# A two-layer graph network on one Trainium2 core: layer 1's edges packed into 196 gathered tiles a chunk, and sort rings of four groups

**Profile.** One profiled execution on the slowest core, in us unless ns is written; L12 is line 12 of the kernel. 1 busy time (PEld: TensorE's weight loads), 2 busy tenths in 40 slices (PEclk: granted clock), 3 DMA queues, 4 the chain that ended last, 5 costly groups with the idle time before them and its releaser, 6 DMA issues.

```text
span 1435.9 us, 25703 instructions
## 1 busy us (share of the span) xinstructions
PE 1093.0 (76%) x5255; PEld 761.2 (53%) x5255; DVE 1012.6 (71%) x3454; ACT 791.9 (55%) x2226; POOL 961.0 (67%) x967
## 2 busy tenths in 40 slices
PE   3578867777778758889899996776767678778875
PEld 3467746555567646767677773444444333333332
DVE  8899588888888896867776757666666454445453
ACT  4899757777878356777777536666666000000000
POOL 0687567766767776566566507777777777777773
PEclk9799979999999989999999998999899675666565
DMA  4011143333333534555565753333333733333336
GB/s 133 2 28 32 40 151 103 94 87 88 95 90 98 98 90 136 158 156 168 162 181 155 147 158 98 105 106 104 106 104 105 90 119 106 103 106 106 104 113 133
DMA packets 85462, 156.30 MB, mean 109 GB/s; under 512 B 18726, under 2 KB 57220, under 8 KB 85380
## 3 DMA queue, kind: packets, MB, share of 16 engines
q0 software_dynamic: 44640, 115.56, 31.7%
q1 hardware_dynamic: 40740, 39.77, 8.3%
HBM read 122.19 MB, written 32.99 MB: 108 GB/s over the span
## 4 chain that ended last, share of the span: by engine, by line
POOL 26%; PE 25%; DVE 16%; issue 15%; ACT 10%; DMA 4%; DVEq 2%; POOLq 1%; ACTq 0%; SPq 0%
POOL rows L375 26%; PE bank L1069 10%; ACT oh_f L415 8%; PE bank L1193 7%; PE bank L1060 6%; DVE x_sb L753 3%; DVE oh_m L738 3%; DVE oh_t L703 2%; DVE oh_p L693 2%; DMA rows<-table,idx_ring 2%; DMA x_sb<-in_x_dram 1%; DVE scan L586 1%; DVEq L745 1%; DVE oh_f L698 1%; PE bank L1041 1%
## 5 line engine op out<-in xcount | busy, mean ns | idle before, releaser
L375 POOL DMA_INDIRECT rows<-table,idx_ring x880 | 856.6, 973 | 391.3 <-issue 252.4
L1069 PE MATMUL bank<-rows,oh_m 128*128 128x256 f32 x1760 | 669.4, 476 | 270.4 <-DVE x_sb L753 120.7
L1069 PEld LDWEIGHTS bank<-rows,oh_m 128*128 128x128 f32 x1760 | 329.6, 223 | 482.6 <-DVE oh_m L741 171.1
L753 DVE TENSOR_TENSOR x_sb<-x_sb,bank 128x256 f32 x880 | 362.8, 412 | 9.1 <-PE bank L1069 8.1
L1060 PE MATMUL bank<-oh_t,oh_f 125*128 125x220 bf16 x2425 | 344.8, 268 | 16.4 <-ACT oh_f L415 12.4
L415 ACT ACTIVATE oh_f<-oh_p,ew_part 125x128 bf16<-125x128 f16 x850 | 324.2, 686 | 44.4 <-DVE oh_p L693 41.5
L1060 PEld LDWEIGHTS bank<-oh_t,oh_f 125*128 125x128 f16 (+1 forms) x2425 | 262.4, 120 | 106.4 <-ACT oh_f L415 20.3
L415 ACT ACTIVATE oh_f<-oh_p,hi 125x128 f16<-125x128 f16 x400 | 269.8, 674 | 43.4 <-DVE oh_p L693 41.5
L448 ACT ACTIVATE idx_ring<-idx 128x4 int32 (+1 forms) x220 | 50.5, 233 | 436.9 <-PE bank L1069 421.4
L703 DVE TENSOR_SCALAR oh_t<-iota_t,pos_t 125x220 bf16<-125x220 f16 x725 | 216.8, 306 | 79.7 <-PE bank L1069 78.7
L415 ACT ACTIVATE oh_f<-oh_p,lo 125x128 f16<-125x128 f16 x400 | 271.1, 678 | 0.0
(11 more groups left out here) (157 smaller groups left out, 619.9 us busy)
## 6 DMA issues: line engine op xcount, KB each, us to landing
table<-stage SPq DMA_DIRECT2D x100, 256.0 KB, 2.8
rows<-table,idx_ring POOLq DMA_INDIRECT x880, 2.8
table<-stage SPq DMA_DIRECT2D x25, 128.0 KB
x_sb<-in_x_dram SPq DMA_DIRECT2D x1, 3072.0 KB
out_dram<-x_sb SPq DMA_DIRECT2D x4, 640.0 KB
w_sb<-in_L_gnn_weight_dram SPq DMA_DIRECT2D x2, 1024.0 KB, 6.6
scattered<-pay,place POOLq DMA_INDIRECT x75
out_dram<-x_sb SPq DMA_DIRECT2D x1, 512.0 KB
```

Of the source, the lines that this page charges most:

```text
L375: pool.indirect_dma_start(out=rows[:, u, :], out_offset=None, in_=tables[s // CH][:, :], in_offset=bass.IndirectOffsetOnAxis(ap=idx_ring[: ...
L753: V.tensor_tensor(acc[:, ds(off, D)], acc[:, ds(off, D)], message_bank(u), ALU.add).then_inc(s_acc, 1)
L1069: TE.matmul(message_bank(u), oh_m[:, u % OR, :], rows[:, u, :], start=True, stop=True).then_inc(s_msg, 1)
```

**Timings so far.**

| what | us |
|---|---|
| median of three runs | 1430.05 (1425.68 to 1442.0) |
| the profiled execution | 1437.78 |
| its span, first to last instruction | 1435.9 |
| POOL busy | 961.0 |
| PE busy | 1093.0 |
| DVE busy | 1012.6 |
| ACT busy | 791.9 |

**Task.**

```python
h = maximum(layernorm(x), 0)                        # layer 0
x = x + segment_sum((h @ W0)[src] * weight[:, None], dst) + b0
h = maximum(layernorm(x), 0)                        # layer 1
xt = einsum('ni,rio->rno', h, W1)                   # 8 relations
x = x + maximum(segment_sum(xt[type, dst], src) + b1, 0)
```

**Change tried.** Layer 1 only: a chunk's edges are packed without gaps into TG = 196 tiles (25,000 edges need 195.3), so a block may begin and end inside a tile. There are still 220 steps a chunk: one for every pair of a tile and a block that it touches, at most 196 + 24. A step multiplies the step's one-hot with the tile's rows, so a tile at a boundary is multiplied twice. Blocks are put in order of size, the last (53 nodes) at the end, so that a bound on the tile of every step (`NEED`) and on the end of every block (`ENDED`) is known beforehand. The tile's ring slot is read by PE into a register from `slot_off`, four steps per load. The decoded indices come by steps; PE turns them and multiplies with `at_tile` to have them by tiles (`turn_index`, `tile_index`).

POOL gathers straight from `idx` (no `idx_ring`) into a ring of 32 slots (`rows1`) that lies where W1 was; both chunks' 392 gathers are written out, and POOL waits before a group of four for the step that could last use the old tiles (the tile's number + 24). PE's phases 2 and 3 and DVE's phase 3 are written out too. Every block's output goes out by itself, in order of size.

All layers: rings of FR = 4 groups for every chunk (20 tile one-hots), and PE takes columns BEHIND = 8 products late for chunk 1, 3 for chunks 2 and 3, running over from group to group, with the close in the last group. The rings of chunks 0 and 1 lie where W1 will be, so W1 is loaded when chunk 1 is sorted (`s_sorted` >= 2).

```diff
-    FR = 2
+    FR = 4
...
-    PELAG = 3
+    BEHIND = (0, 8, 3, 3)
...
+    TG = -(-EP * CC // P)
+    RR = 32
+    BEGIN = [EP * CC * k // (NB - 1) for k in range(NB)]
+    NEED = [t - min(k for k in range(NB) if k == NB - 1 or t - k <= BEGIN[k + 1] // P) for t in range(T)]
+    ENDED = [BEGIN[k + 1] // P + k + 1 for k in range(NB - 1)] + [T]
...
+        rows1 = sb_over("w1_hi", "rows1", [P, RR, D], f32)
...
-            return (oh_p0, oh_f0, SR0) if s == 0 else (oh_p, oh_f, SR)
+            return (oh_p0, oh_f0) if s < CH else (oh_p, oh_f)
...
-            sp.wait_ge(s_sorted, 1)
+            sp.wait_ge(s_sorted, CH)
...
+            for k in range(NB - 1):
+                _, (row,) = nc.values_load_multi_w_load_instructions(
+                    done_row[0:1, k:k + 1], engines=[mybir.EngineType.SP], min_val=0, max_val=(NB - 2) * P,
...
+                sp.wait_ge(s_final, k + 1)
+                sp.dma_start(out[ds(row, P), :], done_block(k)).then_inc(s_out, 16)
...
+            for s in range(CH, NS):
+                pool.wait_ge(s_index, s + 1)
+                for t in range(TG):
+                    g = (s - CH) * TG + t
+                    if t % RF == 0:
+                        if g + RF > RR:
+                            m, before_t = divmod(g + RF - 1 - RR, TG)
+                            pool.wait_ge(s_msg, (CH + m) * T + min(T - 1, before_t + NB - 1) + 1)
+                        pool.nop(nofuse=True)
+                    pool.indirect_dma_start(
+                        out=rows1[:, g % RR, :], out_offset=None, in_=table1[:, :],
+                        in_offset=bass.IndirectOffsetOnAxis(ap=idx[s % 2][:, t:t + 1], axis=0),
+                    ).then_inc(s_rows[g % RR], 16)
...
-                    block_offsets(s)
-                if u == 8:
-                    tile_counts(s)
-                if u == 13:
-                    ended_blocks(s)
+                    order_keys(s)
+                if u == 12:
+                    begin_blocks(s)
                 if u == 18:
-                    tile_offsets(s)
+                    step_tiles(s)
...
-                dve.wait_ge(s_sortfree, c + (SR0 - columns + G + col0(s)))
+                dve.wait_ge(s_sortfree, c + (G + col0(s)))
...
+            def turn_index(s):
+                dve.wait_ge(s_idxturned, s - CH + 1)
+                for h in range(2):
+                    last = V.tensor_copy(idx_T[0:steps_of(h), h, :], index_steps(h))
+                last.then_inc(s_idxT, 1)
+
+            def tile_index(s):
+                dve.wait_ge(s_idxtile, s - CH + 1)
+                V.tensor_copy(idx[s % 2][:, 0:TG], index_tiles).then_inc(s_index, 1)
...
-                    if u == 5:
-                        decode_index(m + 1)
-                    if u == 8:
-                        decode_local(m + 1)
+                    if m + 1 < CH:
+                        if u == BEHIND[m + 1] + 3:
+                            decode_index(m + 1)
+                        if u == BEHIND[m + 1] + 5:
+                            decode_local(m + 1)
+                    else:
+                        if u == BEHIND[m + 1] + 2:
+                            decode_index(m + 1)
+                        if u == 9:
+                            turn_index(m + 1)
+                        if u == 11:
+                            decode_local(m + 1)
+                        if u == 13:
+                            tile_index(m + 1)
...
+            def step_message(m, t, slot):
+                u = t % U
+                pe.wait_ge(s_ohm, t + 1 + m * T)
+                if t == 0 or NEED[t] > NEED[t - 1]:
+                    g = (m - CH) * TG + NEED[t]
+                    pe.wait_ge(s_rows[g % RR], 16 * (g // RR + 1))
+                if u % 2 == 0:
+                    pe.wait_ge(s_acc, t + 3 - RING + m * T)
+                TE.matmul(message_bank(u), oh_m[:, u % OR, :], rows1_flat[:, ds(slot, D)],
+                          start=True, stop=True).then_inc(s_msg, 1)
...
-                    message(m, i, u, first)
-                    if sort and u >= PELAG:
-                        column_of(u - PELAG)
+                    if m < CH:
+                        message(m, i, u, first)
+                    else:
+                        if u % LAG == 0:
+                            got = slots(m, i * U + u)
+                        step_message(m, i * U + u, got[u % LAG])
+                    if sort:
+                        lag = BEHIND[m + 1]
+                        if (not first if u < lag else not last):
+                            j = (u - lag) % U
+                            sort_column(m + 1, i * U + (u - lag), j, j // G, j % G)
+                        if last and u == lag - 1:
+                            sort_edges(m + 1, "close")
-                if sort:
-                    for j in range(U - PELAG, U):
-                        column_of(j)
```

More of the change, by code:

```diff
@@ L285, in gnn_kernel @@
         s_idx = sem("s_idx")
+        s_idxstep = sem("s_idxstep")
+        s_idxturned = sem("s_idxturned")
+        s_idxT = sem("s_idxT")
+        s_idxtile = sem("s_idxtile")
+        s_rows = [sem(f"s_rows{u}") for u in range(RR)]
         s_gather = [sem(f"s_gather{u}") for u in range(U)]
@@ L531, in _ @@
             phase(2)
-            phase(3)
         @block.vector
@@ L977, in _ @@
             phase(2)
+            agg_flat = agg1[:, :, :].rearrange("p b d -> p (b d)")
             def output(t):
-                for b in range(NB):
-                    if DONE[b] == t:
-                        if t == T:
-                            dve.wait_ge(s_acc, NS * T + 1)
-                        V.scalar_tensor_tensor(x1_sb[:, b, :], agg1[:, b, :], 0.0, x1_sb[:, b, :],
-                                               ALU.max, ALU.add).then_inc(s_final, 1)
-            def early_outputs():
-                for t in range(DONE[0], (TI - 1) * U - LAG + 1):
-                    output(t)
-            phase(3, early_outputs, output)
-            last_sums(3, output)
+                if t not in ENDED:
+                    return
+                k = ENDED.index(t)
+                dve.wait_ge(s_acc, (NS - 1) * T + t + 1)
+                if k < NB - 1:
+                    _, (off,) = nc.values_load_multi_w_load_instructions(
+                        done_off[0:1, k:k + 1], engines=[mybir.EngineType.DVE], min_val=0, max_val=(NB - 1) * D,
+                        skip_runtime_bounds_check_because="done_off holds block numbers times D")
+                    got, own = agg_flat[:, ds(off, D)], x1_flat[:, ds(off, D)]
+                else:
+                    got, own = agg1[:, k, :], x1_sb[:, k, :]
+                V.scalar_tensor_tensor(done_block(k), got, 0.0, own, ALU.max, ALU.add).then_inc(s_final, 1)
+            for i in range(TI):
+                message_group(NS - 1, i, first=i == 0, last=i == TI - 1, summed=output)
+            last_sums(NS - 1, output)
         @block.tensor
@@ L1115, in phase @@
                     group(m, i, sort=sort, side=(lambda i, u: sums(m + 2, i, u)) if rank else None)
-                if sort:
-                    sort_edges(m + 1, "close")
-                group(m, TI - 1, side=(lambda i, u: late_sums(m + 2, u)) if rank else None)
+                group(m, TI - 1, last=True, sort=sort, side=(lambda i, u: late_sums(m + 2, u)) if rank else None)
                 if rank:
@@ L1210, in side @@
                         late_sums(CH + 1, u)
+                        turns(CH, u)
                 if i == SI - 2:
                     open_places(CH + 1)
-                if i == TI - 1:
-                    sort_edges(CH, "close")
-                group(1, i, first=i == 0, sort=i < SI, side=side)
+                group(1, i, first=i == 0, last=i == TI - 1, sort=True, side=side)
             close_places(CH + 1)
@@ L1219, in _ @@
                 table_part(t)
-            phase(2)
-            phase(3)
+            for m in range(CH, NS):
+                pe.wait_ge(s_decoded, m + 1)
+                sort = m + 1 < NS
+                if sort:
+                    pe.wait_ge(s_index, m + 1)
+                    sort_edges(m + 1, "open")
+                for i in range(SI):
+                    group(m, i, first=i == 0, sort=sort)
+                group(m, SI, last=True, sort=sort, side=(lambda i, u: turns(m + 1, u)) if sort else None)
 _INS = ['x', 'src', 'dst', 'edge_type_8', 'edge_weight', 'L0_gnn_weight', 'L0_gnn_bias', 'L1_gnn_weight', 'L1_gnn_bias']
```

225 lines of the change are left out of this document (170 added, 55 removed).

**Forecast.** POOL's gathers were taken to bound layer 1, DVE phase 0, PE phase 1. From 1437.8 us profiled, terms of -77.8 gave 1360, and 7.7 less for the runs' median gave 1352 us; range 1323 to 1386.

**Effect.** The edit saved 5.2% of the run time.

The changed kernel takes **1355.86 us** (median of 4 runs, 1354.78 to 1357.56), the kernel before 1427.87 beside it (4 runs, 1422.03 to 1442.0): a ratio of **0.948** [0.941, 0.955], 72 us. The forecast was 1352. The profiled execution of after took 1354.8 us, with a span of 1353.0.

A forecast was written before the change was run, and what follows sets the result against it.

The forecast's parts named there:

- Layer 1's gathers: Layer 1 on POOL: 48 gathers fewer at 1.257 us each, -60.3 us, with the added steps fitting.
- POOL's code: Layer 1: 392 gathers written out instead of looped meet long gaps in straight code, +4 us (0 to 11).
- DVE beside the gathers: Layer 1: gathers overlapping a denser DVE get no longer, 0 us, with 20 us as the worst.
- The end: After the last gather: faster landing without the padding tiles' one-row reads, outputs leaving by block, -7 us (5 to 8 gained).
- Phase 0: Layer 0, chunk 0: four-group rings and columns eight steps late, -18 us (0 to 28); chunk 2's longer rank chain on DVE, +4.5.
- Phase 0 to 1: Between phases: later sort close, more instructions in positions(), W1's 6.6 us load hidden behind products and keys, +2 us (0 to 6).
- Phase 1: Layer 0, chunk 1: PE is the bound with unchanged work, and some gaps close, -3 us (-10 to +4).
- B: Phase 2: steps, not tiles, set the time at 1.257 us a step, so chunk 2 gains nothing: 1382 us; chance 0.08.
- D: Layer 1: PE's slot loads empty PE and slow its steps, 1498 us with a 1 us load; chance 0.03.
- E: Layer 1: packing doesn't shorten POOL's work, through long code gaps, 1412 us or more; chance 0.02.
- A: Layer 0 gains nothing because DVE's own work, not the ring, sets phase 0: 1373 us; chance 0.14.
- C: Layer 0 reaches its floors, -28 and -10 us: 1335 us; chance 0.10.

The follow-up runs named there:

- the ladder: Phase 0 in profiles: 319.2 us before; 326.3 with the change except ring and lateness; 299.8 with four groups; 299.2 columns spread evenly; 297.0 eight steps late.
- the kernel in a row with two groups: Changed kernel with columns three products late, each group's last three taken together at its end, and rings of two groups: 1374.86 us.
- late turn: Changed kernel with chunk 2's indices turned in the table's tail instead of in the last group of phase 1: 1355.58 us.
- four groups in a row: Changed kernel, rings of four groups kept, with columns three products late and each group's last three taken together at its end: 1357.42 us.
- the runs on layer 1: Changed kernel with 48 gathers more, 1416.48 us; with only every second tile gathered and constant slots, 1212.19; with constant slots alone, 1359.63.

**Why the prediction was right, step by step.**

**Layer 1's gathers** (-60.3): right in its mechanism, and -59.0 in size. The added steps fit: POOL waited neither for products nor for the index. The last copy of chunk 3's index ended at 1091.0 and POOL's first gather with it began at 1095.4, so 4.4 us were to spare where the prediction had about 4. The reading that a step needs no more than 0.85 us behind a backlog was taken from phase 3 and holds there with half the gathers (0.71); phase 2, with the sort's columns beside, needs 0.90, still under 1.12. PE's 0.98 us a step in phase 3 was indeed not what a step needs: the same stretch now holds 177.09 us for 436 products, two a step: 0.81. The 1.3 us missing come from a step of 1.26 in place of 1.257.

**POOL's code** (+4): this term was wrong, at 0. Among 391 gaps of straight code none is longer than the ordinary 0.30 or 0.31, so the gap of 2.39 in the earlier trace rows was no rate to carry over. It comes again in after's own scatters, 2.40 us behind the one that starts at 106.24, so it belongs to that place; what it is stays open. The trace now agrees with the rule of the Trainium skill (Runtime: NRT & Kernel Launch, section Instruction fetch mechanics) that the prediction had set aside, that code read in sequence streams in with its block crossings mostly hidden; its sum, 4 us lower, was the better one in this term. The prediction also held the loop's free back edges against the rule, which they aren't: what the Trainium skill says there of stalls is of a taken branch whose target lies outside the two pages held, and no run shows where the loop's lie.

**DVE beside the gathers** (0): right in layer 1, whose mean gather is 0.956 us with DVE at 0.75 and 0.56 of the two stretches. Where DVE has one long instruction with two inputs the gather beside it does stretch. POOL's and DVE's timelines of after:

```profile
493.26 2.96 POOL L412 DMA_INDIRECT rows<-table,idx_ring  x1 [0.30 <-issue]
...
500.65 2.75 POOL L412 DMA_INDIRECT rows<-table,idx_ring  x1 [0.30 <-issue]
```

```profile
493.12 2.29 DVE L1068 TENSOR_TENSOR w_lo<-w_sb,w_hi 128x2048 fp32r<-128x2048 f32 x1
...
500.30 2.28 DVE L1068 TENSOR_TENSOR w_lo<-w_sb,w_hi 128x2048 fp32r<-128x2048 f32 x1
```

Two gathers of 2.96 and 2.75 us, in place of 0.95, started inside two DVE instructions of 2.29 and 2.28 and ended 0.81 and 0.82 us behind them. The Trainium skill (SBUF — State Buffer, section SBUF: two separate sides) says that the loser of the port which DVE and GpSimd share is blocked for the whole instruction; these rows agree. The other way round no row shows it: in before a gather that started first (513.65, 0.96 us) and DVE's same instruction behind it (514.16, 2.28 us) both took their usual time. DVE's instructions of layer 1 are short, and the 20 us at worst didn't come.

**The end** (-7): right (-8.0), and the padding reading behind it too. The landing in the chain was 2.79 where it took 4, and from the last store to the end 4.4 us pass (1348.57 to 1353.0) where it took 6. SP's timeline of after, its last row, beside the earlier trace rows:

```profile
1348.57 0.31 SPq L382 DMA_DIRECT2D out_dram<-done_last  x1
```

**Phase 0** (-18, with +4.5 for the rank chain): the mechanism was right, ring first and lateness second, with the clock as a part that it had not seen. The size was right only against a typical run of before: some -11 net, against -22.2 in the profiles. The rank chain was sized well: on DVE it grew from 16 instructions and 3.1 us to 32 and 6.9, and it waits 1.6 for PE (`tile_off` in the waits of after) where it waited 0.5: some +5 of the ladder's +7.1. The expectation of the kernel in a row with two groups has 8.1 us for the chain, which the trace doesn't bear out; some 2 us of that rung stay open. The rest, ring and lateness, is then about -16 for the -18 forecast.

**Phase 0 to 1** (+2): +0.9. But the cover under W1 was mis-sized. The load took 15.6 us, not the 6.6 of the earlier trace rows, for it met the padding gathers (7.4 with their indices spread). Its median on the page, and the product that waited for it (PE's timeline):

```profile
w_sb<-in_L_gnn_weight_dram SPq DMA_DIRECT2D x2, 1024.0 KB, 15.6
```

```profile
487.26 0.52 PE L1231 MATMUL bank<-zeros 125*128 125x440 bf16 x1 [5.17 <-DMA w_sb<-in_L_gnn_weight_dram]
```

PE stood 5.17 us, and DVE's keys and positions reach to the first `oh_p` at 487.82: the cover held with under 1 us to spare.

**Phase 1** (-3): wrong, +5.2, beyond the range's -10 to +4. Two steps failed. "PE is the bound, and its work is the same": it has 18 instructions more, for the chain's sums and the turning, 1.5 us. And "the chain of chunk 3 is in DVE's gaps": PE waits 3.7 us longer in all, 1.4 of it where the chain ends and 2.0 in the last group, both for DVE's sums. It isn't the place of the turning (late turn: 359.9), and neither ring nor lateness (359.9 with four groups in a row, 362.4 with two). The traces show the loss and its place; no run took the chain or the turning out.

So the forecast gain was 77.8 and the measured one 72.0. Phase 1 is 8.2 us worse than forecast, phase 0 2.4 (taken as typical), the tiles 1.3; POOL's code is 4 better, the way into phase 1 1.1, the end 1.0. That the time itself came within 4 us of 1352 is in part luck: errors of both signs, and a median of before that was 2.2 us lower beside after (1427.87) than in the forecast (1430.05). Rivals B and D are excluded by the runs on layer 1, E by the gaps; A and C by phase 0, at -11 neither at nothing nor, with phase 1, at its floors.

**What to carry to other kernels.**

Where one engine issues at a fixed step (here 1.26 us a gather), count its instructions: 48 fewer, or 48 more, moved the time by the same 60 us, whatever the shares of the chain say. A ring between two engines that each wait for the other is worth checking for depth before its consumer is reordered: two groups to four gave 17 us at the medians (1374.86 to 1357.42), the reordering 0 to 2 beside four groups; with two, spreading the columns cost 20.6. And when a stage gains, take its size from a typical run: about half of phase 0's gain in the profiles probably was the one run of before that had been profiled.

**What the runs showed of the hardware.**

Gathers in a row whose 128 indices all name one row land slowly: the longest landing of a profile was 9.0 to 11.1 us (late turn, after, before), where with layer 0's padding spread the longest was 4.7 and with all padding spread the last was 4.0. Such gathers keep the DMA engines 0.75 to 0.96 busy at 85 to 135 GB/s and slow what lies beside them: the 2 MB of W1 took 13.1 to 15.6 us with them, 7.4 with the indices spread. In the changed kernel neither moved the time; in the kernel before the last landing did, by 7.1 us of the profile.

PE's mean granted clock in phase 3 rose from 0.64 to 0.80 with 24 tiles fewer in the same 220 steps, and was 0.98 with half the gathers: steps that follow closer run at the higher of the two levels (2.4 GHz) for more of the time. Over 200 to 470 it was 0.98 or 0.99 with rings of four groups, 0.91 to 0.98 with two.

A ring of two groups didn't only cost time but made it uncertain: runs within 19.4 us of each other, longer where the granted clock was lower, against 4.4 us with four groups.
